# One head of the weighted sum moved ahead of the key projection, and a prologue with stepped query projections

## What was changed

In a main cycle `weigh` of the first half block is split: head 0 is issued after the second maxima, ahead of keys and values; head 1 stays behind them. This holds in all cycles from 1 to 255 but the second of each pair. Keys are projected 36 blocks ahead and maxima 34. In the prologue, x is loaded first, in four pieces, and the query weights of the first pair apart from the others; the transposes of the normalised x come ahead of all keys, and their copies are shared by two engines; keys and queries have one bank each; and the query projections go out in single matmuls, 7 for 5 blocks, between the maxima.

```diff
-K_AHEAD = 38
-M_AHEAD = 35
+K_AHEAD = 36
+M_AHEAD = 34
...
+        def query_steps(g):
+
+            return min(DT * PAIRS, DT + max(0, -(-(g - 1) * 7 // 5)))
...
+        KEY_BANK, QUERY_BANK = O[:, 0], O[:, 1]
...
+                for t in range(QT):
+                    sp.dma_start(x[:, t, :], a["x"][0, t * P:(t + 1) * P, :]).then_inc(x_loaded[t], 16)
+                for n in range(2):
+                    load_wq(n, slice(0, P))
                 load_w(0, 0)
-                sp.dma_start(x, a["x"][0].rearrange("(t p) d -> p t d", p=P)).then_inc(x_loaded, 16)
                 for b in range(3):
                     load_ctx(b)
                 for n in range(2):
-                    sp.dma_start(wq[n], a["L0_xattn_Wq"].rearrange("(k p) n -> p k n", p=P)[
-                        :, 2 * n:2 * n + 2]).then_inc(wq_loaded, 16)
+                    load_wq(n, slice(P, HX * DH))
...
+                def query_step(n):
+
+                    p, k = divmod(n, DT)
+                    if k == 0 and p > 0:
+                        pe.wait_ge(q_lo, p)
+                    if n == DT:
+                        pe.wait_ge(wq_loaded[1], 32)
+                    i = nc.tensor.matmul(QUERY_BANK, wq[k // 2][:, k % 2, p * P:(p + 1) * P], xnT[:, k, :],
+                                         start=(k == 0), stop=(k == DT - 1))
+                    if k == DT - 1:
+                        i.then_inc(q_filled, 1)
...
-                    project_keys(g, O[:, early_bank(g, 0)])
-                    if g in Q_AFTER:
-                        if Q_AFTER[g] == 0:
-                            turn_queries()
+                    if g >= 1:
                         pe.wait_ge(k_lo, g)
-                        project_queries(Q_AFTER[g], O[:, early_bank(g, 1)])
+                    project_keys(g, KEY_BANK)
...
+                    for n in range(query_steps(g - 1) if g else 0, query_steps(g)):
+                        query_step(n)
...
                     if has_m(c):
                         pe.wait_ge(m_red, unit + 1)
                         maxima(unit + 1, MAX)
+                    early = (0,) if 1 <= c < BLOCKS and j != 1 else ()
+                    if early:
+                        weigh(2 * c - 2, early)
                     if has_v(c):
                         pe.wait_ge(exp_done, 2 * c + 1)
                         if has_k(c):
...
                     if 1 <= c <= BLOCKS:
-                        weigh(2 * c - 2)
+                        weigh(2 * c - 2, (1,) if early else (0, 1))
                         weigh(2 * c - 1)
```

More of the change, by code:

```diff
@@ L156, in cross_attention @@
         rec = sb("rec", [P, 2, QT])
+        warm = sb("warm", [P, 2])
         stats, mv, rs = sb("stats", [P, QT, 6]), sb("mv", [P, QT, 2]), sb("rs", [P, 7, QT])
@@ L170, in cross_attention @@
         wq = [t[:, half:].bitcast(F32).rearrange("p (k n) -> p k n", n=HX * DH) for t in (KH, KL)]
-        x_loaded, wq_loaded, ctx_loaded = sem("x_loaded"), sem("wq_loaded"), [sem(f"ctx_loaded{i}") for i in range(LOADS)]
+        x_loaded, wq_loaded, ctx_loaded = [sem(f"x_loaded{t}") for t in range(QT)], [sem(f"wq_loaded{i}") for i in range(2)], [sem(f"ctx_loaded{i}") for i in range(LOADS)]
         ctx_hi, ctx_up, ctx_lo = sem("ctx_hi"), sem("ctx_up"), sem("ctx_lo")
-        ln_step, root, turned, turned_out = sem("ln_step"), sem("root"), sem("turned"), sem("turned_out")
+        ln_step, root, turned = sem("ln_step"), sem("root"), sem("turned")
+        turned_dve, turned_act, warm_set = sem("turned_dve"), sem("turned_act"), sem("warm_set")
         q_filled, q_hi, q_lo = sem("q_filled"), sem("q_hi"), sem("q_lo")
@@ L186, in cross_attention @@
         FIRST, LAST = -K_AHEAD, BLOCKS + 1
-        Q_AFTER = {1: 0, 3: 1, 6: 2, 9: 3, 12: 4, 15: 5, 18: 6, 21: 7}
         SA, SB, MAX = slot
@@ L216, in k_cols, with queries_ended @@
             return slice(at, at + width)
-        def early_bank(g, queries):
-            return (g + sum(k < g for k in Q_AFTER) + queries) % 2
+        def query_steps(g):
+            return min(DT * PAIRS, DT + max(0, -(-(g - 1) * 7 // 5)))
+        def queries_ended(g):
+            return range(query_steps(g - 1) // DT, query_steps(g) // DT)
+        KEY_BANK, QUERY_BANK = O[:, 0], O[:, 1]
         def halves():
@@ L235, in load_ctx, with load_wq @@
                         :, :, b * BLOCK:(b + 1) * BLOCK]).then_inc(ctx_loaded[b % LOADS], 16)
+                def load_wq(n, part):
+                    sp.dma_start(wq[n][:, :, part], a["L0_xattn_Wq"].rearrange("(k p) n -> p k n", p=P)[
+                        :, 2 * n:2 * n + 2, part]).then_inc(wq_loaded[part.start > 0], 16)
+                for t in range(QT):
+                    sp.dma_start(x[:, t, :], a["x"][0, t * P:(t + 1) * P, :]).then_inc(x_loaded[t], 16)
+                for n in range(2):
+                    load_wq(n, slice(0, P))
                 load_w(0, 0)
-                sp.dma_start(x, a["x"][0].rearrange("(t p) d -> p t d", p=P)).then_inc(x_loaded, 16)
                 for b in range(3):
@@ L277, in _ @@
             def _(pool):
+                nc.gpsimd.memset(warm[:], 1.0).then_inc(warm_set, 1)
                 nc.gpsimd.memset(keep.ident[:], 0.0).then_inc(ident_set, 1)
@@ L369, in max_row, with weigh @@
                     i.then_inc(r_filled, 1)
-                def weigh(k):
+                def weigh(k, heads=(0, 1)):
                     p, kb = divmod(k, 2 * NBLOCK)
@@ L379, in weigh @@
                     high, low = ph[:, k % P_RING], PL[:, k % P_RING]
-                    for h in range(2):
+                    for h in heads:
                         for q in range(QT - 1):
@@ L393, in weigh @@
                                              start=False, stop=(kb == 2 * NBLOCK - 1), skip_group_check=True)
-                    i.then_inc(pv_done, 1)
+                    if 1 in heads:
+                        i.then_inc(pv_done, 1)
                 def early_cycle(c):
@@ L412, in early_cycle @@
                     g = c + K_AHEAD
-                    if g >= 2:
-                        pe.wait_ge(k_lo, g - 1)
-                    pe.wait_ge(q_lo, sum(k < g for k in Q_AFTER))
-                    project_keys(g, O[:, early_bank(g, 0)])
-                    if g in Q_AFTER:
-                        if Q_AFTER[g] == 0:
-                            turn_queries()
-                        pe.wait_ge(k_lo, g)
-                        project_queries(Q_AFTER[g], O[:, early_bank(g, 1)])
+                    if g >= 1:
+                        pe.wait_ge(k_lo, g)
+                    project_keys(g, KEY_BANK)
+                    if g == 0:
+                        pe.wait_ge(wq_loaded[0], 32)
+                        pe.wait_ge(turned_dve, 2)
+                        pe.wait_ge(turned_act, 2)
+                    for n in range(query_steps(g - 1) if g else 0, query_steps(g)):
+                        query_step(n)
                 def turn_queries():
@@ L430, in turn_queries @@
                         i.then_inc(turned, 1)
-                    pe.wait_ge(wq_loaded, 32)
-                    pe.wait_ge(turned_out, DT)
                 def cycle(c):
@@ L466, in cycle @@
                     if 1 <= c <= BLOCKS:
-                        weigh(2 * c - 2)
+                        weigh(2 * c - 2, (1,) if early else (0, 1))
                         weigh(2 * c - 1)
+                turn_queries()
                 pe.wait_ge(consts_set, 5)
@@ L514, in early_cycle @@
                     g = c + K_AHEAD
-                    if g + 2 < NBLOCK:
-                        ctx_high(g + 2)
                     if g == K_RING - 16:
                         act.wait_ge(q_filled, PAIRS)
-                    keys_high(g, O[:, early_bank(g, 0)])
-                    if g in Q_AFTER:
-                        queries_high(Q_AFTER[g], O[:, early_bank(g, 1)])
+                    keys_high(g, KEY_BANK)
+                    for p in queries_ended(g) if g else (0,):
+                        queries_high(p, QUERY_BANK)
+                    if g + 3 < NBLOCK:
+                        ctx_high(g + 3)
                     weights_high(c)
@@ L544, in cycle @@
                     weights_high(c)
+                act.wait_ge(warm_set, 1)
+                nc.scalar.activation(warm[:, 1:2], warm[:, 0:1], ACT.Sqrt)
+                act.wait_ge(ln_step, LN_VAR)
+                nc.scalar.activation(rs[:, 1, :], rs[:, 0, :], ACT.Sqrt).then_inc(root, 1)
                 w_high(0, 0)
                 ctx_high(0)
+                for d in (2, 3):
+                    act.wait_ge(turned, d + 1)
+                    nc.scalar.activation(xnT[:, d, :], slot[d // 2][:, d % 2, :], ACT.Copy).then_inc(turned_act, 1)
                 ctx_high(1)
-                act.wait_ge(ln_step, LN_VAR)
-                nc.scalar.activation(rs[:, 1, :], rs[:, 0, :], ACT.Sqrt).then_inc(root, 1)
+                ctx_high(2)
                 for c in range(FIRST, 0):
@@ L646, in early_cycle @@
```

(11 more changed lines are left out.)

## The program it belongs to

```python
# x: (1, 512, 512); ctx: (1, 8192, 384); 16 heads of 64
h = layernorm(x)
q, k, v = h @ Wq, ctx @ Wk, ctx @ Wv
attn = softmax(q @ k.T / sqrt(64))          # 512 x 8192 for each head
x = x + (attn @ v) @ Wo + bo                # the change acts in here
x = x + causal_self_attention(layernorm(x)) # 16 heads of 32, rotary
x = x + mixture_of_experts(layernorm(x))    # 8 experts, 2 of them for a row
```

## Baseline

| what | value |
|---|---|
| median of three runs | 2031.7 us |
| profiled execution, its own time | 2034.62 us |
| its span | 2032.8 us |
| TensorE, ScalarE, VectorE, GpSimd busy | 93%, 65%, 60%, 57% |
| first and last matmul of the scores' last term (L358) | 144.9 and 1623.7 us |
| exponential (L528), high part (L535), low part on GpSimd (L299), mean | 1021, 1050, 2140 ns |
| maximum reduction on VectorE (L601), mean | 1224 ns |
| GpSimd's low part in the cycle of the rows below | starts at 614.58, takes 2.13 us |
| 1580 to 1600 us (no keys left): TensorE, GpSimd busy | 18.97, 18.15 us |

### Profiler output for the unedited kernel

How to read it: one execution, slowest core, us unless ns; L and a number is a source line. 1 busy time by engine, 2 the same in 40 slices (tenths; PEclk the granted TensorE clock), 3 DMA queues, 4 the chain that set the end, 5 groups by cost and what they waited for, 6 DMA issues and landing times. The chain is left out here.

```text
span 2032.8 us, 53835 instructions
## 1 busy us (share of the span) xinstructions
PE 1895.7 (93%) x23292; PEld 1284.3 (63%) x23292; DVE 1225.6 (60%) x1806; ACT 1313.0 (65%) x1603; POOL 1167.3 (57%) x576
## 2 busy tenths in 40 slices
PE   6869999999999999999999999999999978778998
PEld 3437777777776777677767777767666644454444
DVE  5896667666666666666667666766521136556443
ACT  4647776777777777777777777777778806654441
POOL 3437777777767676767676767676888820120000
PEclk9999999999999999999999999999999999887999
DMA  6300000000000000000000000000022000004310
GB/s 209 117 5 2 6 6 2 2 6 5 2 6 5 2 2 6 6 2 2 6 6 2 2 6 2 2 2 2 2 64 86 17 2 21 1 1 151 119 62 21
DMA packets 32149, 49.45 MB, mean 24 GB/s; under 512 B 2728, under 2 KB 18216, under 8 KB 31920
## 3 DMA queue, kind: packets, MB, share of 16 engines
q1 hardware_dynamic: 31920, 46.06, 7.0%
HBM read 43.96 MB, written 1.05 MB: 22 GB/s over the span
## 5 line engine op out<-in xcount | busy, mean ns | idle before, releaser
L299 POOL TENSOR_TENSOR pl<-p,ph 128x1024 f16<-128x1024 f32 x512 | 1084.5, 2140 | 426.2 <-ACT ph L535 426.2
L601 DVE TENSOR_REDUCE cmx<-slot 128x2 f32<-128x1024 f32 x512 | 623.7, 1224 | 316.9 <-PE slot L342 316.9
L528 ACT ACTIVATE p<-slot 128x1024 f32<-128x1024 f32 x512 | 496.4, 1021 | 327.7 <-PE slot L358 327.7
L535 ACT ACTIVATE ph<-p 128x1024 f16<-128x1024 f32 x512 | 510.9, 1050 | 0.0
L383 PE MATMUL pv<-vt,ph 128*128 128x129 f16 x3072 | 373.7, 220 | 3.9 <-POOL pl L299 2.7
L385 PE MATMUL pv<-vt,pl 128*128 128x65 f16 x3072 | 366.9, 193 | 0.0
L331 PE MATMUL slot<-w_hl,store 128*128 128x128 f16 x4608 | 299.4, 219 | 9.1 <-ACT p L528 9.0
L331 PEld LDWEIGHTS slot<-w_hl,store 128*128 128x128 f16 x4608 | 275.7, 98 | 32.8 <-ACT p L528 27.8
L383 PEld LDWEIGHTS pv<-vt,ph 128*128 128x128 f16 x3072 | 280.5, 97 | 5.1 <-POOL pl L299 4.3
L385 PEld LDWEIGHTS pv<-vt,pl 128*128 128x128 f16 x3072 | 278.4, 98 | 0.0
L319 PE MATMUL slot<-store,w_hl 128*128 128x256 f16 x1962 | 252.2, 274 | 8.2
(11 more groups left out here) (187 smaller groups left out, 2121.0 us busy)
## 6 DMA issues: line engine op xcount, KB each, us to landing
store<-in_ctxT SPq DMA_DIRECT2D x32, 384.0 KB, 3.4
store<-in_L_ffn_w_in SPq DMA_DIRECT2D x8, 1024.0 KB, 7.6
store<-in_L_ffn_w_out SPq DMA_DIRECT2D x8, 1024.0 KB, 5.6
store<-in_L_xattn_Wo SPq DMA_DIRECT2D x1, 2048.0 KB, 9.2
w_raw<-in_wk_pairs SPq DMA_DIRECT2D x8, 192.0 KB, 2.3
w_raw<-in_wv_pairs SPq DMA_DIRECT2D x8, 192.0 KB, 2.4
p<-in_x SPq DMA_DIRECT2D x1, 1024.0 KB, 6.0
k_high<-in_L_xattn_Wq SPq DMA_DIRECT2D x1, 1024.0 KB, 9.6
```

Source lines behind the costliest of these rows:

```text
L299: nc.gpsimd.tensor_tensor(PL[:, k % P_RING], p32[:, k % P32_RING], ph[:, k % P_RING], ALU.subtract).then_inc(pl_ready, 1)
L528: nc.scalar.activation(p32[:, k % P32_RING], W[:].rearrange("p h n -> p (h n)"), ACT.Exp, scale=EXP_SCALE).then_inc(exp_done, 1)
L535: nc.scalar.activation(ph[:, k % P_RING], p32[:, k % P32_RING], ACT.Copy).then_inc(ph_ready, 1)
L601: nc.vector.tensor_reduce(cmx[:, p % 2, :, 2 * (b % 2) + unit % 2, b // 2], W[:], X_AXIS, ALU.max).then_inc(m_red, 1)
```

## Forecast, written ahead of the run

The prediction took TensorE as the bound where most of the time goes, though with holes; 39 us from the main loop and net 13 from the prologue made 52 us, so 1980 us, range 1957 to 2010.

## Timing with the edit

Run time went down by 1.2%.

| | before | after |
|---|---|---|
| median | 2031.76 us (2030.87 to 2032.94) | 2007.56 us (2006.03 to 2007.91) |
| span of the profiled execution | 2032.8 us | 2005.5 us |
| first and last matmul of the scores' last term | 144.9, 1623.7 us | 131.7, 1596.0 us |
| second maxima of a cycle, start to start of what follows | 0.42 us (keys) | 0.31 us (early head) |

The ratio is 0.9879, with an interval of 0.9862 to 0.9896: 24 us faster by the medians, 21 to 28 us by the interval. The two traces are 27.3 us apart; the traced execution before took 2034.62 us, 3 us more than the median, so sums over the traces come out some 3 us larger than the medians.

What follows compares the result with a forecast made beforehand.

Steps and rivals of the forecast that it cites:

- a hole in the main loop: TensorE, second maxima to keys: a 0.21 us stall, 186 times, filled by one head of the weighted sum; 39 us gained.
- The prologue's term: Before the main loop: spread steps, earlier maxima and two blocks fewer, less work paid back later; net 13 us gained.
- the slack before the next scores: Main cycle: values finish some 0.15 us later, which the slack still holds.
- The cycles without keys: After the keys end: GpSimd is at 18.15 of 20 us, so nothing was expected.
- the spread steps: Prologue, query projections no longer in bursts: perhaps 0.3 us back for each of 20 blocks, 6 us.
- an earlier start: Prologue: x first and a small first piece of the query weights start the maxima some 5 us sooner.
- two blocks fewer: Prologue: two blocks fewer at about 2.5 us take 5 us.
- 3 paid back: Main loop: two key projections and one maxima pair moved out of the prologue cost about 3 us.
- The strongest case against: Main loop: head waits for GpSimd or delays values past scores, adding 0.25 us a cycle; about 2069 us; slower: 0.06.
- the modelled end of the values: Ordinary cycle: weighted sum runs from 614.15 (612.98 + 1.17) to 615.50 us, so a head takes about 0.34 us.

## Afterwards

### Why the prediction was right in its direction and wrong in its size

The forecast was 1980 us, 52 us faster: 39 from a hole in the main loop and a net 13 from the prologue. Measured were 2007.56 us, 24 faster. The prologue's term held as a sum; the main loop's did not.

**The main cause of what was measured: half of the gap in TensorE's cycle was no wait.** The prediction read 0.42 us between the starts of the second maxima and the keys, took off 0.21 for streaming, and counted the other 0.21 as a stall that the early head would fill. The head did run at once, and the ordinary cycle fell by only 0.11 us, from 5.89 to 5.78. The other 0.10 us is the price of going from matmuls on 64 rows to matmuls on the full array, a seam that no earlier work fills. It stayed ahead of the early head (0.31 us from the maxima's start where pairs of one shape follow at 0.21). With the second maxima issued twice in the kernel before, the cycle grew by 0.10 us: the hole had held 0.11 us of the added 0.21. A semaphore wait without a change of shape, from the early head to the keys, left only the usual 0.03 us between starts. With the head ahead of the maxima, one more change of shape there and back, the cycle took 5.99 us instead of 5.78, and the kernel 2042.25 us instead of 2007.56.

The Trainium skill, page "TensorEngine Tiling (Array Packing)", section "Tiling Modes", under "Key Properties", says that a change of tiling mode drains the engine. This case's traces agree that such a change costs time, about 0.10 us each; that it is a drain that passes in it, no run here shows.

**The head was not free in the cycles where VectorE is late.** The prediction let the keys and values move later by 0.15 us, as the slack before the next scores would hold it. They moved by 0.25 (the keys start 0.67 us behind the second maxima instead of 0.42), and in ordinary cycles the slack holds that. But ScalarE then evicts the keys later, and where the next pair's projection weights are split into fp16 halves (at the end of cycles 12 and 20 of a pair) it comes to its half of that later too, and VectorE to the other half, while TensorE begins its next cycle sooner; in the cycle behind a weight split TensorE waited 1.06 us for the maxima's reduction instead of 0.71, and the cycle grew from 6.67 to 7.01. With the head left in its old place in just the cycles of the splits, these were 6.67 again and the kernel took 2004.58 us. In a pair, 27 ordinary cycles give 2.97 us; cycles 13 and 21 take back 0.69, cycle 1 0.34 and cycles 29 and 30 0.24. That leaves 1.70 us a pair, and 12.24 us over the cycles with keys by the two traces, where the forecast had 39. For cycles 1, 29 and 30 no kernel was run by itself; with the head put back they too were as before.

**The cycles without keys gave something.** Nothing was expected there with GpSimd at 18.15 of 20 us. But GpSimd still waited 0.46 us a cycle for ScalarE, and a cycle fell from 4.69 to 4.57 us, in all 4.1 us, with GpSimd's wait now 0.34. In these cycles (1455 to 1620 us before, 1430 to 1590 after) TensorE had waited 8.8 us for the exponential ahead of the values and now waits 0.3.

**The prologue was right as a sum, not in its parts.** Forecast were 6 us from the spread steps, 5 from an earlier start, 5 from two blocks fewer, and 3 paid back: 13 net. By the traces the first exponential comes 13.15 us sooner and 1.75 are paid back: 11.4, with some 1.6 us of spread between kernels of the same prologue. That the sum came so near is luck: 9.5 us of it is the start of the maxima (31.0 to 21.5 us), and from there to the first scores' last term it is 110.2 us instead of 113.9, the two blocks left out and the spread query steps included. Which of the prologue's changes brought the earlier start was not tried one by one. With the head back in its old place, the rest of the change alone took 2023.58 us against 2031.51, 7.9 us less.

The strongest case against, a head that waits for GpSimd's low part in the main loop, did not come in the cycles with keys: in an ordinary one it starts as soon as the switch is through. In the cycles without keys it does wait: weight loads of the heads stood idle 16.7 us for GpSimd there, against 1.4 before, and the cycles still became shorter.

One reading of the rows was a little off and changed nothing: the weighted sum was taken to begin at the modelled end of the values, 614.15 us, but by the starts of its matmuls it begins at 613.98, and a head takes 0.36 us instead of 0.34.

### What to carry to other kernels

Of a gap between two matmuls of different array shapes only so much can be filled as is left when the seam's own price is taken off; read that price from a seam of the same kind with no wait in it, or issue the earlier work twice and see how much the hole takes. Moving work into a hole moves all that stood behind it: follow the engines that are fed by it into the few cycles that carry extra work, and leave the old order there. Each further alternation between 64-row and full-array matmuls cost two seams here, 0.21 us a cycle, so work of one shape belongs together.

### What was not expected of the hardware

The seam of 0.10 us between 64-row and full-array matmuls, in both directions, was not foreseen; the trace calls it "issue" and it hides in the modelled ends of the matmuls, so TensorE shows as busy through it.

In the prologue after, the granted clock fell to 0.69 in the stretch from 100 to 110 us, behind a stretch in which TensorE was busy for 5.25 of 10 us; before, no stretch of the prologue showed less than 1.00. The other three kernels with this prologue show such stretches too, at 0.66 to 0.83. A key projection of nine matmuls took 2.10 us there, against 1.16 at the full clock (2.4 GHz; the lower level is 1.2):

```profile
93.82 1.16 PE L337 MATMUL pv<-store,w_hl 128*128 128x256 f16 x9 [0.35 <-DVE k_low L601]
...
101.91 2.10 PE L337 MATMUL pv<-store,w_hl 128*128 128x256 f16 x9 [0.76 <-DVE k_low L601]
```

VectorE was busy for 9.62 of these 10 us, so little of it can have reached the end; what it cost was not tried by itself.
